# Halving the tokens at 2304 in a two-layer transformer kernel, and placing the front's weight traffic at other steps

## The edit

The tokens of a sequence are halved at 2304 in place of 2308, and the first core's window begins at -512. The second layer loses its four-token tile and its key group of 128 tokens; its first four tiles of 128 have one key chunk of 128 fewer. The first layer keeps the four-token tile, which for the first core of a sequence now lies ahead of token 0, so that its attention output and its result are multiplied by a zero (one for the second core). In the front wqT and wout are loaded at x steps 29 and 31 (before: 16 and 23), and wv at 12 (before: 9). Four w1 chunks are cast in the outer attention (before: 3), two in the first key groups (before: 5), and two between the units of the first layer's first attention. The first five w1r loads move from ahead of that attention to its units 20 to 28.

```diff
-HALF0 = 2308
+HALF0 = 2304
+NT0 = 19
-T0 = (-508, 1280)
+T0 = (-512, 1280)
...
-KVG += [KvGroup(1, 384, 128, 4, 0)]
 KVG += [KvGroup(1, 512 + GW * g, GW, GW, 4) for g in range(NG)]
-KV0 = [2, 9]
+KV0 = [2, 8]
...
-    TILES.append(AttTile(_l, 0, U0, 4, 384, 1, 0, 5, 0))
+    if _l == 0:
+        TILES.append(AttTile(_l, 0, U0, 4, 384, 1, 0, 5, 0))
     for _i in range(18):
         _q = 512 + 128 * _i
-        _k = _q - 512 if _l == 0 else max(384, _q - 512)
+        _k = _q - 512 if _l == 0 else max(512, _q - 512)
...
-        if i in (5, 12, 19):
-            o.put("w1c", l=0, i=i // 7)
+        if i in (4, 9, 14, 19):
+            o.put("w1c", l=0, i=i // 5)
...
 def kv_groups_of(f):
-    return [0, 1, 2] if f == 0 else [8, 9] if f == 6 else [f + 2] if f < 6 else [f + 3]
+    return [0, 1, 2] if f == 0 else [f + 2]
...
             out = out + [kr[g][j]] + kq[g][j + 2:j + 3]
-            if j % 2 == 1 and 4 * (g - 1) + j // 2 < 5:
-                q = 4 * (g - 1) + j // 2
-                out = out + [("w1c", dict(l=0, i=3 + q, v=QK0[g] + j + 1))]
+            if j == 5:
+                out = out + [("w1c", dict(l=0, i=3 + g, v=QK0[g] + j + 1))]
...
+        if f < 0 and k in (3, 20):
+            out.append(("w1c", dict(l=0, i=6 + k // 20, j0=HEADS * units[k][0] + units[k][1])))
+        if f < 0 and k >= 20 and k % 2 == 0 and (k - 20) // 2 < RW1:
+            out.append(("w1l", dict(l=0, i=(k - 20) // 2)))
...
     o.put("b2ld", l=0)
-    for n in range(RW1):
-        o.put("w1l", l=0, i=n)
...
-                    if i in (2, 9, 16, 23):
-                        w = (2, 9, 16, 23).index(i)
+                    if i in (2, 12, 29, 31):
+                        w = (2, 12, 29, 31).index(i)
...
-                    if l == 0 and i >= 3:
+                    if l == 0 and i in (4, 5):
                         gp.wait_ge(s_kd, s.v)
-                    if l == 1:
+                    if l == 1 or i >= 6:
                         S = BY["S", s.j0].a
                         gp.wait_ge(full_a[S % 2], S // 2 + 1)
...
-                                    op=OP.mult).then_inc(free_v, 1)
+                                    op=OP.mult).then_inc(s_ovz if m == 4 else free_v, 1)
+                    if m == 4:
+                        v.wait_ge(s_ovz, 1)
+                        v.tensor_scalar(out=on[0:m, :], in0=on[0:m, :], scalar1=zm[0:m, :], scalar2=None,
+                                        op0=OP.mult).then_inc(free_v, 1)
```

More of the change, by code:

```diff
@@ L459, in v_last @@
     return [max(a for a in of if a % 2 == q) // 2 + 1 for q in range(2)]
-NU0 = HEADS * (NT // 2)
+NU0 = HEADS * NT0
 def pr_no(u):
@@ L572, in _prep_core @@
     zc = np.ones((128, 1), np.float32)
-    zc[U0 - 1 - 384, 0] = float(s)
+    zc[U0 - 1 - 384:, 0] = float(s)
     d = {
@@ L583, in _prep_core @@
         "zero": np.zeros((128, 512), np.float32),
-        "zerob": np.zeros((128, 8, 125), bfloat16),
+        "zerob": np.zeros((128, 8, 1), bfloat16),
         "wk": np.ascontiguousarray(np.asarray(inp["L0_attn_Wk"]).reshape(8, 128, DIM).transpose(1, 0, 2)),
@@ L634, in build_program @@
     zero_d = din("zero", [128, 512])
-    zerob_d = din("zerob", [128, 8, 125], BF16)
+    zerob_d = din("zerob", [128, 8, 1], BF16)
     fw_d = [din(nm, [128, 8, DIM]) for nm in ("wk", "wv", "wqT", "wout")]
@@ L646, in build_program @@
     b2_d = [din(f"b2_{l}", [1, DIM]) for l in range(2)]
-    out_d = nc.dram_tensor("out", [NOWN, DIM], F32, kind="ExternalOutput").ap()
+    out_d = nc.dram_tensor("out", [NOWN - 4, DIM], F32, kind="ExternalOutput").ap()
     def dsp(name, shape, dt=F32):
@@ L682, in build_program @@
         mus = sbt("mus", [128, 38], F32)
-        mus0 = sbt("mus0", [4, 2], F32)
+        zm = sbt("zmb", [4, 1], F32)
         wqkv = sbt("wqkvb", [128, 12288], BF16)
@@ L769, in build_program @@
         s_xfs = [sem(f"xf_out{i}") for i in range(NXR)]
-        s_sg, s_mu0 = sem("o_sigma"), sem("mini_sigma")
+        s_sg, s_ovz = sem("o_sigma"), sem("mini_edge")
         s_arow = sem("bias_row")
@@ L810, in turn_a @@
                 t.wait_ge(s_hTa, half_act[s.a - 2] + 1)
-        N_C0, N_C1 = 2, 17
+        N_C0, N_C1 = 2, 18
         def mask_of(tile, p, w):
@@ L829, in sync_program @@
                       (spread.rearrange("p (j r) -> p j r", j=8), spread_d), (swapm, swap_d), (maskt, masks_d),
-                      (minit, mini_d), (zc, zc_d), (qk[0], qk_d[0]), (qk[1], qk_d[1]), (lgb[0], lgb_d[0]),
+                      (minit, mini_d), (zc, zc_d), (zm, zc_d[124:128, :]), (qk[0], qk_d[0]), (qk[1], qk_d[1]), (lgb[0], lgb_d[0]),
                       (lgb[1], lgb_d[1]), (b1[0], b1_d[0]), (b1[1], b1_d[1]))
@@ L848, in sync_program @@
                         sy.dma_start(out=xT_d[0][:, :, 0:1].rearrange("c p u -> p c u"),
[L849 to L852, removed]
+                                     in_=zerob_d, allow_slow_non_contiguous=True).then_inc(s_zf, 16)
                 elif k == "ph":
@@ L871, in sync_program @@
                     X, S = TILES[i], BY["S", u].a
-                    w, r = 128 * X.nk, max(X.m, 16)
+                    w = 128 * X.nk
                     sy.wait_ge(free_a[S % 2], S // 2 + 1)
@@ L876, in sync_program @@
                         sy.wait_ge(full_v if which else s_av, no)
-                    sy.dma_start_transpose(out=pbuf[pT_no(u)][:, 0:w].rearrange("p (j q) -> p j q", q=128)[:, :, 0:r],
-                                           in_=pbuf[pr_no(u)][0:r, 0:w]).then_inc(s_pT[u % NB1], 16)
+                    sy.dma_start_transpose(out=pbuf[pT_no(u)][:, 0:w].rearrange("p (j q) -> p j q", q=128),
+                                           in_=pbuf[pr_no(u)][:, 0:w]).then_inc(s_pT[u % NB1], 16)
                 elif k == "b2ld":
@@ L896, in sync_program @@
                     if s.g == 0:
-                        sy.wait_ge(s_zf, 32)
+                        sy.wait_ge(s_zf, 16)
                         old = BY["os", NWT - 1].a
@@ L908, in sync_program @@
                         for q in range(2):
-                            last = [m for m in range(2 * 19) if m % 2 == q
+                            last = [m for m in range(2 * NT0) if m % 2 == q
                                     and TILES[W2N[m][1]].q0 < G.u0 + G.wd][-1]
@@ L925, in sync_program @@
                     if X.l == 1:
[L926 to L929, removed]
+                        for w in (W2OF[i - NT0 + 1, 0], W2OF[i - NT0 + 1, 1], W2OF[i - NT0, 1]):
                             sy.wait_ge(s_rst[w % 4], 16 * (w // 4 + 1))
@@ L941, in sync_program @@
                     if l == 1:
-                        w = W2OF[NT // 2 - 1, 1]
+                        w = W2OF[NT0 - 1, 1]
                         sy.wait_ge(s_rst[w % 4], 16 * (w // 4 + 1))
@@ L959, in sync_program @@
                     if hf == 1:
-                        if at % (NT // 2) == NT // 2 - 1:
+                        if at in (NT0 - 1, NT - 1):
                             sy.wait_ge(s_tail, 16 * (X.l + 1))
@@ L1043, in gpsimd_program @@
                                  in_=x2r[i % NXR][r:128, :]).then_inc(s_xfs[i % NXR], 16)
-                    if i == 3:
-                        gp.wait_ge(s_sg, 1)
-                        gp.dma_start(out=mus0, in_=mus[124:128, 0:2]).then_inc(s_mu0, 16)
                 elif k == "oy" and i % 2 == 1:
@@ L1069, in gpsimd_program @@
                         gp.wait_ge(s_sg, 19)
-                        gp.wait_ge(s_mu0, 16)
                     ad = gp.tensor_tensor(out=rs[i % 4][0:m, :], in0=rs[i % 4][0:m, :],
@@ L1077, in gpsimd_program @@
                         c = 2 * ((TILES[at].q0 - 384) // 128)
-                        ms2 = mus0 if m == 4 else mus[:, c:c + 2]
-                        gp.tensor_scalar(out=x2l[i % 2][0:m, :], in0=x2l[i % 2][0:m, :], scalar1=ms2[0:m, 1:2],
-                                         scalar2=ms2[0:m, 0:1], op0=OP.mult, op1=OP.add).then_inc(s_rad0, 1)
+                        gp.tensor_scalar(out=x2l[i % 2], in0=x2l[i % 2], scalar1=mus[:, c + 1:c + 2],
+                                         scalar2=mus[:, c:c + 1], op0=OP.mult, op1=OP.add).then_inc(s_rad0, 1)
                         gp.wait_ge(s_rad0, 2 * (q + 1))
@@ L1088, in gpsimd_program @@
                     gp.wait_ge(free_b[hf], (W.b1 if hf else W.b0) + 1)
-                    dst = x1_d if X.l == 0 else out_d
-                    gp.dma_start(out=dst[own(X.q0):own(X.q0) + X.m, 512 * hf:512 * hf + 512],
+                    dst, r0 = (x1_d, own(X.q0)) if X.l == 0 else (out_d, X.q0 - 512)
+                    gp.dma_start(out=dst[r0:r0 + X.m, 512 * hf:512 * hf + 512],
                                  in_=rs[i % 4][0:X.m, :]).then_inc(s_rst[i % 4], 16)
@@ L1691, in vector_program @@
                     m, w = X.m, 128 * X.nk
-                    if n == NU0:
-                        v.memset(prs[0:16, 0:640 * NB1], 0.0)
-                        v.drain()
                     v.wait_ge(full_a[s.a % 2], a + 1)
@@ L1725, in vector_program @@
```

(16 more changed lines are left out.)

## The program it belongs to

```python
x = x + _L0_attn_ref(_layernorm(x), Wq, bq, Wk, bk, Wv, bv, Wo, bo)   # keys: means of 64 tokens
x = x + _L0_ffn_ref(_layernorm(x), ...)                               # two times _layer

def _layer(x, wqkv, qs, ksc, wo, lg, lb, w1, b1, w2, b2):
    h = shift_token(x)                       # second half of the columns from the token before
    q, k, v = jnp.split(h @ wqkv, 3, axis=-1)
    q, k = l2norm(q) * qs, l2norm(k) * ksc   # per head
    q, k = rotary_xpos(q, k)
    o = local_attention(q, k, v)             # key j for query i: i - 512 <= j <= i
    x = x + o @ wo
    h = layernorm(shift_token(x)) * lg + lb
    a, g = jnp.split(h @ w1 + b1, 2, axis=-1)
    return x + (a * gelu(g)) @ w2 + b2
```

## The kernel as it stood

| | before |
|---|---|
| median of 3 runs | 2382.15 us (lowest 2379.23) |
| the profiled execution's own time | 2397.79 us |
| its span, slowest core (7) | 2396.2 us (8 cores: 2360.9 to 2396.2) |
| TensorE busy | 2093.3 us, 87%; VectorE 52%, ScalarE 36%, GpSimd 16% |
| chain that ended last | TensorE 67%, VectorE 9%, DMA 9% |
| 0 to 120 us | DMA share 0.96, then 0.93 (halves of 60 us); TensorE busy 43.5 us |
| 180 to 360 us | VectorE busy 54.3 to 56.3 us of each 60; DMA share 0.66 to 0.86 |
| 360 to 560 us | TensorE busy 133.0 us; DMA share 0.77, 0.95, 1.01, 0.82, 0.74 (stretches of 40 us) |
| 560 to 620 us | TensorE busy 55.5 us; DMA share 0.30 |

### One profiled run, no edit

The page is one execution under the profiler, slowest core; times in us unless marked ns, Lnnn a source line. Parts: engine busy times, 40 slices in busy tenths (PEclk is TensorE's granted clock), DMA queues, the critical chain, the costliest instruction groups (busy, mean ns, idle before and its releaser), DMA issues.

```text
span 2396.2 us, 42553 instructions; the slowest of 8 cores (2360.9 to 2396.2 us)
## 1 busy us (share of the span) xinstructions
PE 2093.3 (87%) x13344; PEld 1059.4 (44%) x13344; DVE 1250.0 (52%) x2253; ACT 864.4 (36%) x1830; POOL 384.0 (16%) x444
## 2 busy tenths in 40 slices
PE   3359995668999989999899798899998999989987
PEld 1134442234545545545455443354453544535443
DVE  5559994544455455554555524554545545464531
ACT  3223453234254343543434322433423333242420
POOL 0022330000020120110201100203213031121203
PEclk7569997657999999999999877899999999999999
DMA  9956788983585795837448653478568484765753
GB/s 231 201 132 127 142 129 139 110 176 86 178 151 127 198 150 159 167 98 212 112 155 173 118 157 100 116 238 191 137 210 166 128 225 113 227 140 183 168 152 110
DMA packets 213806, 373.42 MB, mean 156 GB/s; under 512 B 111194, under 2 KB 131290, under 8 KB 211480
## 3 DMA queue, kind: packets, MB, share of 16 engines
q1 hardware_dynamic: 191736, 261.55, 40.5%
q0 software_dynamic: 21856, 109.16, 25.9%
HBM read 342.20 MB, written 86.86 MB: 179 GB/s over the span
## 4 chain that ended last, share of the span: by engine, by line
PE 67%; DVE 9%; DMA 9%; issue 5%; DVEq 4%; ACT 3%; SPq 2%; ACTq 0%; POOL 0%; POOLq 0%
PE pg L1345 29%; PE pg L1358 10%; PE pa L1218 5%; DMA wqkvb<-xs 4%; PE pa L1265 3%; PE pa L1313 3%; PE pa L1253 2%; DMA xTb<-xT_sp 2%; PE pa L1268 2%; DMA pr<-pr 2%; PE pa L1180 2%; DVE ng L1696 2%; DVEq L1542 2%; PE pt L1277 1%; PE pg L1197 1%
## 5 line engine op out<-in xcount | busy, mean ns | idle before, releaser
L1345 PE MATMUL pg<-hT,w1r 128*128 128x384 bf16 (+1 forms) x4224 | 722.0, 330 | 0.3
L1345 PEld LDWEIGHTS pg<-hT,w1r 128*128 128x128 bf16 x4224 | 411.9, 99 | 292.0 <-issue 23.0
L1358 PE MATMUL pg<-w2s,ms 128*128 128x512 bf16 (+1 forms) x1672 | 459.8, 387 | 5.7 <-DVE ms L1777 5.7
L1777 DVE SCALAR_TENSOR_TENSOR ms<-pg,b1b,gl 128x384 bf16<-128x384 f32 (+1 forms) x264 | 163.2, 618 | 434.7 <-PE pg L1345 434.6
L1478 ACT ACTIVATE pr<-pa,ng 128x640 bf16<-128x640 f32 (+4 forms) x304 | 229.5, 755 | 427.3 <-DVE ng L1696 399.2
L1696 DVE TENSOR_REDUCE ng<-pa 128x1 f32<-128x640 f32 (+4 forms) x304 | 233.5, 772 | 185.8 <-PE pa L1268 183.4
L1508 ACT ACTIVATE gl<-pg,b1b 128x384 bf16<-128x384 f32 (+1 forms) x264 | 153.6, 582 | 487.4 <-PE pg L1345 487.2
L1071 POOL TENSOR_TENSOR rs<-rs,b2b 128x512 f32<-128x512 f32 (+1 forms) x76 | 96.6, 1274 | 533.0 <-DMA rs<-mid_sp 527.3
L1358 PEld LDWEIGHTS pg<-w2s,ms 128*128 128x128 bf16 (+1 forms) x1672 | 133.0, 98 | 82.0 <-issue 14.4
L1265 PE MATMUL pa<-kring,qb 64*128 64x128 bf16 (+4 forms) x656 | 135.5, 295 | 24.0 <-ACT pr L1478 21.2
L1218 PE MATMUL pa<-xTb,wqkvb 128*128 128x384 bf16 (+2 forms) x864 | 151.8, 321 | 2.2 <-DVE xin L1735 1.8
(11 more groups left out here) (165 smaller groups left out, 2456.1 us busy)
## 6 DMA issues: line engine op xcount, KB each, us to landing
w1r<-w1b_sp SPq DMA_DIRECT2D x264, 512.0 KB, 4.0
w1b_sp<-w POOLq DMA_DIRECT2D x14, 1536.0 KB, 20.6
mid_sp<-xin POOLq DMA_DIRECT2D x72, 256.0 KB, 4.4
rs<-mid_sp SPq DMA_DIRECT2D x72, 256.0 KB
wqkvb<-xs SPq DMA_DIRECT2D x32, 512.0 KB, 17.2
x2r<-xs SPq DMA_DIRECT2D x22, 512.0 KB, 6.8
xf_sp<-x2r POOLq DMA_DIRECT2D x18, 512.0 KB, 11.7
xTb<-xT_sp SPq DMA_DIRECT2D x24, 384.0 KB, 6.7
```

Of the source, the lines that this page charges most:

```text
L1345: mm = t.matmul(pg[:, 512 * q:512 * q + w], w1r[n % RW1][:, 1024 * q + 128 * c:1024 * q + 128 * c + 128], hT[:, 388 * c + c0:388 * c + c0 ...
L1358: mm = t.matmul(pg[0:X.m, 512 * hf:512 * hf + 512], ms[:, 388 * j + q0:388 * j + q0 + X.m], w2s[:, DIM * j + 512 * hf:DIM * j + 512 * hf + ...
L1777: v.scalar_tensor_tensor(out=ms[:, c0:c0 + w], in0=pg[:, 512:512 + w], scalar=b1[l][:, NJ + i:NJ + i + 1], in1=gl[n % 2][:, 0:w], op0=OP.a ...
```

## On the chip

The edit saved 3.9% of the run time.

The changed kernel takes 2287.41 us (median of 4 runs, 2279.43 to 2292.08). The ratio to the kernel before is 0.9605, with a 95% interval of 0.9557 to 0.9653: 94 us less, 83 to 106 by the interval. The prediction said 2327 us, 55 us less.

The account below looks back on a forecast made before the run. The prediction took the front (0 to 560 us) as bound by DMA and the seam by TensorE. Savings of 27 + 32 = 59 us, shaded by 4, gave 2382 - 55 = 2327 us, range 2285 to 2364.

Parts of the forecast that it names:

- the front: Start of the kernel, 0 to 560 us, bound by DMA: moved weight loads and w1 casts save 27 us net.
- the seam: Where the layers meet, bound by TensorE: dropping the 128-token key group and the four-token tile saves 32 us.
- The key group: Seam: dropping the second layer's 128-token group saves 11 us of work and 4 us of idle time for weights and xT.
- The tile with its key chunks: Seam: second product 11.4 us, output product, transposes and layer norm about 3, dropped key chunks another 3.
- The tile's second product: Seam: the four-token tile's 44 matmuls at 0.26 us, 11.4 us saved.
- The dropped key chunks of four other tiles: Seam: key chunks that four tiles no longer read, about 3 us saved.
- its first half: Front, x steps: wqT and wout loaded behind the last x tile, 12 us saved net.
- The 40 us: Front: x steps end some 40 us earlier, as each of their stalls follows a cast load of a folded weight.
- The 28 us: Front: about 28 us handed back, as wqT and wout must still land before their products.
- The second half of the front: Before first attention: the sync queue's 27.9 us stall nearly goes, 25 us; collisions and late w1r loads give back 10.
- The 4 us taken off the sum: Whole kernel: the summed saving of 59 us shaded by 4 us for losses that could not be placed.
- The rival: Front byte-bound to 560 us; moved casts delay attention, whose waits swallow half the seam: 2366 us; within 2% had chance 0.39.

## Afterwards

### Why the direction was right and the size too small

The prediction was faster by 55 us (2327 us, range 2285 to 2364); measured were 94 us, 2287.4 us, near the lower end. Here w1 and w2 are the first and second product of the MLP, each done group by group. The main cause is the one the prediction named second, in the seam, the stretch from the end of the fifth group's w2 to the end of the seventh's, where the second layer begins: the second layer's four-token tile and its key group of 128 tokens are gone. With the halving at 2304 alone the kernel took 0.9731 of the time before, 64 us less; with the placement of the front's loads and casts alone 0.9843, 37 us less. The seam was forecast to lose 32 us. In the traces it lost 57 us, from 350.2 with the front part alone to 293.0 in the changed kernel, and some 15 us more on six cores whose clock had fallen in it in the profile of before. What was mis-sized are the waits around the key group and the cost of the tile.

**The key group was priced at 15 us and costs 33.** The prediction summed its products (2.6 us for values, 2.7 us for key columns), 11 us with the rest, and added 4 us of waits. With the group put back into the changed kernel the seam grew from 293.0 to 325.9 us, and the ratio from 0.9605 to 0.9736. From the end of the fifth group's w2 to the end of the sixth's, TensorE was busy for 15 us more (150.6 and 135.7) and idle for 18 us more (31.7 and 14.0): the work was priced nearly right, the waits at less than a quarter. The largest single wait comes from the order of steps. Two key groups need 36 places, and the tail of attention and the w1 product offer 29. Seven steps, inverse norms and scalings on VectorE, stood behind the last w1 matmul, and TensorE had next to nothing to do for 13.7 us; without the group that gap is 1.1 us. With two steps at a place and the group still there, it was 2.2 us, and the seam 10.5 us shorter, of which the timed runs show 2 to 3 us, within their noise. So the order explains a third of the 33 us in the traces, and the rest is there wherever the steps stand. Part of that is the w1 stretch, 18.4 us longer with the group: the 24 value matmuls of the larger group, done ahead of w1 where the small group is missing, stood in it, together with all 64 of its key matmuls in place of 32.

**The tile with its key chunks was priced at 17 us and costs 24**, and in other places than said. The tile's second product was taken as 11.4 us and its 44 matmuls measured 11.1 us of TensorE time, but that stretch became only 6 us shorter; the attention woven into it may set its length. The attention units were hardly priced, and there the stretch of the sixth group's w2 became 18.3 us shorter (72.9 to 54.6). Eight units of four tokens take eight places in a chain from scores over maximum and exponential to transpose, and an exponential of 4x128 took 356 ns where one of 128x128 took 368. Few tokens make a unit little cheaper. The dropped key chunks of four other tiles, forecast at 3 us, are within the same 24 us and were not measured alone.

**The front was forecast at 27 us and gave 25 in the trace of the kernel with that part alone**, 31 to 34 in three other profiled kernels that have it. That the number came near is in part luck, as two errors of its first half cancelled. The prediction had the x steps, which norm and sum all tiles of the sequence, end 40 us earlier once wqT and wout are loaded behind the x tiles, and 28 us handed back in the wait for them. With these loads alone moved, the x steps ended 23.5 us earlier and only 1.5 us were handed back. The 40 us rested on every stall of the x steps following a cast load. One of 15.7 us was still there, though the cast before it had landed and the next was not yet issued. The 28 us rested on waits adding to the chain: between the x steps and the first outer scores there are 33 us of fold work in any case, and wout landed inside them.

The second half of the front, the w1 casts and loads out of the way of attention's first tiles, was forecast at 15 us net. The first attention, from its first scores to the first w1, took 113 us before and 102 to 104 us in the five profiled kernels with these steps moved: 9 to 11 us less. With this part alone the key groups ahead of it took 9 us more (from the last outer scores to the first scores of the layer it is 110 us before and 118 with this part alone), so that the first w1 began when it had before; in the changed kernel they did not (109 us). The sync queue's stall in issuing the load of xTb, the transposed x of a key group, did go, as forecast (27.9 to 0.9 us). But it did not hold attention back as a whole, as the prediction read it: on the core of that row the first scores began at 475.8 us, inside the stall of 462.6 to 490.4. What came late was the xin tile, the part of x that the first attention tile's output is added to, and on the slowest core its own landing grew from 6.2 to 20.9 us.

What lifts 25 us to the timed 37 is in part the slowest core, which sets the time: the latest start of the first w1 moved by 32 us (587.6 to 555.6), the median by 25. In part it may be the clock below: the cores of the kernel before had a mean granted clock of 0.934 in the executions timed beside this one, its two undisturbed cores in the profile 0.936 and 0.939.

**The 4 us taken off the sum for losses that could not be placed** did not show: the stretches from the first w1 to the seam are as long as before.

**The rival**, that the front is bound by bytes and gives everything back in attention, is refuted: the first w1 begins 34 us earlier in the changed kernel, and the seam's gain is there in full.

### What to carry to other kernels

A leftover tile or group costs more than its rows or columns say: it takes places in the chain of steps and moves the work of its neighbours. Count its steps and the places that the woven stretch offers, look at what stands behind the last product, and compare how long the main engine is idle, not only what it does. A load that slows a stream can be moved behind it if its first user has other work ahead of it in any case; price the wait from the user's start, not from the end of the stream. And after a stall at a queue shrinks, read on to the landing of the data that was wanted: on the slowest core here 27 us of stall went, and 8 us of them arrived.

### What the runs showed of the hardware

The granted clock has a third value besides the two of 1.2 and 2.4 GHz (0.5 and 1.0 in the records): 0.81. In the profile of before, six cores were at 0.81 for 137 to 141 us of some 160 us of the seam, cores 4 and 5 for no part of it. Against cores 4 and 5 it cost the six 10 to 23 us: the same w1 products took 373 ns each on core 7 and 329 ns on core 4. The cores of a pair (0 and 1, 2 and 3, 6 and 7) fell together, a few microseconds after their clock had risen from 0.5 to 1.0. The same happened on six cores with the w1 casts and loads alone moved, and for at most 6 us in the seam with the front part alone, with the halving alone and with the key group kept.

```profile
core 4: 2360.9 us, clock 0.936
...
core 7: 2396.2 us, clock 0.918
```

These are the spans and mean clocks of two cores in the profile of before. The Trainium skill, page "TensorE: Matmul & The Clock Gate", section "Seeing it yourself", tells of a peak-current limiter that takes a whole die to 13/16 of the clock once three of its cores run dense matmuls. The value agrees (13/16 = 0.8125). The extent does not: here two cores of a die stayed at 1.0 while the other two were at 0.81, and after the change all eight were granted 1.0 through the whole w1 and w2 work behind the seam, but for a few stretches at 0.5. What decides whether a pair falls was not found. The profile of before happened to hold it on its slowest core, so the difference of the two profiles (109 us) overstates that of the timed runs (94 us).
